# Second squared norms, second hidden tile and token shift in another order, in the window stage of a fused kernel

## The chip, the cores and the metric

The kernel runs on one core of one Trainium2 chip. The metric is the device time of one execution in microseconds (us). Before the change three runs took 1829.37, 1830.98 and 1825.07 us; their median is 1829.37.

## The reference

Two blocks stand behind each other on one sequence of 4096 tokens with 256 channels. The first is x + A(norm(x)) + F(norm(x)): A is a gated state-space convolution, F two layers of windowed attention with a feed-forward part. The second is a recurrent block (a running weighted mean) beside a dense product. The change touches F alone, whose layer is, cut to what matters:

```
h = shift_token(x)                      # the upper half of the channels comes from the token before
q, k, v = split(h @ wqkv)               # 8 heads of 64
q = l2norm(q) * q_scale ; k = l2norm(k) * k_scale
q, k = rotary_xpos(q, k)                # x * cos * scale + rotate_half(x) * sin * scale
o = local_attention(q, k, v)            # windows of 128, keys of the window and the one before, softmax
x = x + o @ wo
h = layernorm(shift_token(x)) * lg + lb
a, g = split(h @ w1 + b1)               # 682 channels each
x = x + (a * gelu(g)) @ w2 + b2
```

The program computes in f32 with products of split bf16 parts: each f32 factor is kept as a high and a low bf16 part, and a product is three matmuls (lines 98 to 100).

## The kernel before

The stage is `stage_windows`. A turn is one chunk of 512 tokens in one layer: 8 chunks times 2 layers make 16 turns, n = 0 to 15, and they run as two loops with unrolled turns between (turn 7, turn 15). Every engine has its own program, an order written out by hand; the engines meet in counting semaphores: `now(engine, signal, turn, k)` waits until the k-th event of that turn. A waiting instruction holds everything behind it on its engine.

A turn has two halves. In the attention there are 16 units, a unit being one window of 128 tokens and one pair of heads. TensorE makes scores for two units at a time (a round, `scores`, line 1478; round d holds units 2d and 2d + 1), VectorE masks them and takes the row maximum (`mask_and_top`, 1779), ScalarE makes the exponentials and their sums (`softmax`, 2006), VectorE inverts the sums (`invert_sums`, 1787), GpSimd norms the probabilities (`norm_probs`, 2114), TensorE turns them over (`turn_probs`, 1496), VectorE copies the turned ones of the even units and ScalarE those of the odd ones (`copy_turned`, 1793 and 2013), and TensorE weighs the values (`weigh_values`, 1512). In iteration d TensorE's order is: scores of round d, turning of units 2d - 3 and 2d - 2, weighing of units 2d - 5 and 2d - 4. So the scores of round d + 2 stand behind the turning of unit 2d. Rounds 0 and 1 are made during the feed-forward half of the turn before. VectorE's loop also holds the result of the turn before (`add_result`, 1881) in iteration 3, and the token shift of the next chunk: `shift_high` (1680, 1684) at the start of iteration 5 and `shift_low` (1689) at the start of iteration 7. The shift is first read by the value products of the next chunk at the end of the attention.

In the feed-forward half the queries and keys of the next chunk are made beside it. TensorE projects eight tiles (j = 0 to 7); ScalarE copies each (`raw`, 1966) and squares it (`raw2`, kept in `end_loads`, 1967). `sum_squares(n + 1, 0)` and `(n + 1, 1)` (1451) add the squares of the first and of the last four tiles with f32 matmuls; the second writes bank 3 and needs all eight squares. ScalarE takes the logarithm and the exponential of the sums (`rk`, 1973 and 1976), and `spread_norms` (1462) spreads the result over the partitions. The feed-forward product of tile j has a gate half (bank 2 + j % 2) and a linear half (bank 4 + j % 2), six matmuls each; ScalarE makes the gelu of the gate (`ge`, 2057), VectorE multiplies (`hidden_tile`, 1860), ScalarE rounds to bf16 (`wide`, 2050), GpSimd subtracts for the low part (`split_hidden`, 2122). Banks 2 to 5 are the banks of the eight projected tiles too, so the first products wait until ScalarE has read them. In `feed_forward`, with a next chunk, tile 0 is gate, second squared norms, linear; tile 1 is gate (after the logarithm has read bank 3), linear, then `spread_norms`. Between them VectorE runs the rotation of the next queries and keys (`with_cosines` 1704, `with_sines` 1710, `rotate` 1716, `scale_unit` 1725 and 1728) in the order written in `queries_and_keys_and_feed_forward`.

Of the kernel before, what the change touches and what calls it, by code (L numbers as in the profile page):

```python
# [42 lines left out]
FF = 682  # L43
# [1071 lines left out]
def stage_windows(nc, a, m, sem):  # L1115
# [6 lines left out]
    UNITS = SUB * PAIRS  # L1122
# [9 lines left out]
    with ExitStack() as ctx:  # L1132
# [94 lines left out]
        raw_ready = signal("raw_ready", 2 * PAIRS)  # L1227
# [4 lines left out]
        rk_ready = signal("rk_ready", 2 * 2)  # L1232
# [43 lines left out]
        def now(eng, signal, turn, k=None):  # L1276
            eng.wait_ge(signal.sem, signal.at(turn, k))
# [130 lines left out]
        def _(pe):  # L1408
# [38 lines left out]
            def sum_squares(n, half):  # L1447

                now(pe, raw2_ready, n, 4 * half + 4)
                for t in range(4):  # L1450
                    last = mm(ps[32 * t:32 * t + 32, norm_bank(half), :], pairs[:, is_key(t), HEAD - 16:HEAD + 16],
                              raw2[:, 4 * half + t, :], start=True, stop=True)
                last.then_inc(ss_done.sem, 1)
# [100 lines left out]
            def feed_forward(n, layer, next_made):  # L1554
# [10 lines left out]
                for j in range(FFT - 1):  # L1565
                    if j >= 2:
                        now(pe, ge_ready, n, j - 1)
                    elif next_made is not None:
                        if j == 0:
                            now(pe, raw_ready, next_made, 5)  # L1570
                            now(pe, raw2_ready, next_made, 5)
                        else:
                            now(pe, rk_ready, next_made, 3)
                    for bank, first, done in ((2 + j % 2, FF, g_done), (4 + j % 2, 0, a_done)):
                        if j < 2 and bank >= 4 and next_made is not None:
                            if j == 0:
                                sum_squares(next_made, 1)
                            now(pe, raw_ready, next_made, 7 + j)
                            now(pe, raw2_ready, next_made, 7 + j)
                        if j >= 2 and bank >= 4:  # L1580
                            now(pe, hidden_ready, n, j - 1)
                        at = first + j * P
                        up_product(bank, lambda r, kt: w1[:, r, kt, at:at + P], first=(at == FF)).then_inc(done.sem, 1)
                    if j == 1 and next_made is not None:
                        spread_norms(next_made, 1)
                now(pe, hidden_ready, n, FFT - 2)
# [80 lines left out]
        def _(dve):  # L1667
# [73 lines left out]
            def queries_and_keys_and_feed_forward(n):  # L1741

                sum_squares(n)
                with_cosines(n + 1, 1)
                rotate(n + 1, 0)
                scale_centred(n)
                with_sines(n + 1, 1)
                split_normed(n)
                rotate(n + 1, 1)
                now(dve, carried, n + 1)  # L1750
                scale_unit(n + 1, 0)
                scale_unit(n + 1, 1)
                with_cosines(n + 1, 2)
                hidden_tile(n, 0)
                with_sines(n + 1, 2)
                with_cosines(n + 1, 3)
                hidden_tile(n, 1)
                rotate(n + 1, 2)
                hidden_tile(n, 2)
                with_sines(n + 1, 3)  # L1760
                hidden_tile(n, 3)
                scale_unit(n + 1, 2)
                rotate(n + 1, 3)
                hidden_tile(n, 4)
                last_hidden_tile(n)
                scale_unit(n + 1, 3)
                last_low_part(n)

            def attend(n, next_chunk=None, next_layer=None, last_chunk=None, first=False):
# [29 lines left out]
                                    oT[:, HI, :, w * P:(w + 1) * P], ALU.subtract).then_inc(ot_ready.sem, 1)  # L1799

                for u in range(UNITS + 7):
                    if u == 5 and next_chunk is not None:
                        shift_high(n + 1, next_chunk, next_layer)
                    if u == 7 and next_chunk is not None:
                        shift_low(n + 1, next_chunk)
                    if u < UNITS:
                        mask_and_top(u)
                    if 1 <= u <= UNITS:
                        invert_sums(u - 1)
                    if u == 3 and last_chunk is not None:  # L1810
                        add_result(n - 1, last_chunk)
                    if 3 <= u < UNITS + 3 and (u - 3) % 2 == 0:
                        copy_turned(u - 3)
                    if u >= 10 and (u - 10) % PAIRS == 0:
                        split_output((u - 10) // PAIRS)
# [125 lines left out]
        def _(act):  # L1941
# [56 lines left out]
            def attend(n, next_made):  # L1998
# [19 lines left out]
                        .then_inc(oT_hi.sem, 1)  # L2018

                for u in range(UNITS + 5):  # L2020
                    if u < UNITS:
                        softmax(u)
                    if 3 <= u < UNITS + 3 and (u - 3) % 2 == 1:
                        copy_turned(u - 3)
                    if u == UNITS + 4 and next_made is not None:
                        values(next_made, 0, n)
                        values(next_made, 1, n)
                    if u >= 8 and (u - 8) % PAIRS == 0:
                        copy_output((u - 8) // PAIRS)
# [611 lines left out]
```

## Time and profile before

| | |
|---|---|
| median of three runs | 1829.37 us (1825.07 to 1830.98) |
| profiled execution, its own time | 1826.03 us |
| its span, first to last instruction | 1824.3 us |
| busy TensorE, weight loads, VectorE, ScalarE, GpSimd | 1638.1, 882.0, 1272.1, 1110.1, 588.0 us |
| window stage | from about 374 to 1612 us of the span |
| mean granted TensorE clock | 0.974 of full speed |

A busy share is an average over the whole span. A row in order of time gives the start in the span, the duration, engine, line, operation, output and inputs, a count of merged instructions, and in square brackets how long the engine sat idle before it and what ended that. Matmuls are pipelined: their start times are spaced closer than their durations. The same holds, by about 0.1 us, for VectorE and ScalarE.

### The profile page before, as it was taken

What the parts mean: (1) busy time and instruction counts of PE and PEld (TensorE: products, weight loads), DVE (VectorE), ACT (ScalarE), POOL (GpSimd) and SP (SyncE); (2) the same over time, 40 slices, a digit from 0 to 9 for tenths busy, and PEclk for the clock granted to TensorE, in tenths of its full rate; (3) what the DMA queues carried; (4) which work ended last, traced back from release to release, by engine and by line L of the source; (5) the groups of instructions that cost most, each with busy time, mean ns of one, the idle gap of its engine ahead of it and who ended that gap; (6) DMA issues with size and microseconds to landing.
All of it is one profiled execution on the core that took longest, in us unless ns stands there. A gap on an engine that the chain in (4) does not pass through costs nothing. (4 is left out here: it accounts for less than half of the span.)

```text
span 1824.3 us, 35020 instructions
## 1 busy us (share of the span) xinstructions
PE 1638.1 (90%) x11012; PEld 882.0 (48%) x11128; DVE 1272.1 (70%) x2814; ACT 1110.1 (61%) x2406; POOL 588.0 (32%) x791
## 2 busy tenths in 40 slices
PE   3569999969999999999999999999999999778996
PEld 2534444425445454454554545545455454434665
DVE  8744454356867869678686786867868678439996
ACT  4824343446767667676676667766677567437773
POOL 0537575603314234142341423414224142310000
PEclk9889999989999999999999999999999999899998
DMA  3741313150221312213132321221211212410200
GB/s 102 203 134 53 105 52 99 48 124 20 55 46 23 69 23 46 46 23 69 23 82 58 83 64 23 46 46 34 58 28 41 46 34 74 82 35 23 69 25 35
DMA packets 77302, 107.13 MB, mean 59 GB/s; under 512 B 10856, under 2 KB 52920, under 8 KB 76984
## 3 DMA queue, kind: packets, MB, share of 16 engines
q1 hardware_dynamic: 75064, 102.16, 22.1%
q0 software_dynamic: 2176, 4.19, 1.3%
q8 instruction: 32, 0.52, 0.1%
q14 instruction: 30, 0.25, 0.0%
HBM read 57.70 MB, written 14.90 MB: 40 GB/s over the span
## 5 line engine op out<-in xcount | busy, mean ns | idle before, releaser
L2114 POOL TENSOR_SCALAR norm_work<-norm_work,inv_sums 128x256 f32<-128x256 f32 x512 | 257.4, 515 | 222.1 <-DVE inv_sums L1787 221.3
L2006 ACT ACTIVATE norm_work<-masked,neg_top 128x256 f32<-128x256 f32 x512 | 255.1, 500 | 87.7 <-DVE neg_top L1779 76.7
L2122 POOL TENSOR_TENSOR wide<-hidden,wide 128x512 bf16<-128x512 f32 x80 | 108.4, 1355 | 559.9 <-ACT wide L2050 559.9
L1779 DVE CUSTOM_DVE_ANT_0 masked<-banks,mask 128x256 f32<-128x256 f32 x496 | 188.2, 419 | 20.4 <-PE banks L1478 13.4
L1496 PE MATMUL banks<-ident,norm_work 128*128 128x128 f32 x1024 | 154.6, 283 | 25.3 <-POOL norm_work L2114 15.9
L100 PE MATMUL banks<-oT,layer_parts 128*128 128x512 bf16 x448 | 170.8, 381 | 0.8
L99 PE MATMUL banks<-oT,layer_parts 128*128 128x512 bf16 x432 | 164.7, 381 | 5.4 <-issue 2.1
L98 PE MATMUL banks<-oT,layer_parts 128*128 128x512 bf16 x432 | 165.0, 382 | 3.9 <-DVE oT L1852 3.9
L1496 PEld LDWEIGHTS banks<-ident,norm_work 128*128 128x128 f32 x1024 | 110.9, 141 | 76.5 <-POOL norm_work L2114 29.5
L1512 PE MATMUL banks<-wide,V 128*64 128x128 f32 x2048 | 140.1, 279 | 0.0
L1704 DVE TENSOR_TENSOR with_cos<-raw,rope 128x1024 f32<-128x1024 f32 x64 | 92.5, 1446 | 58.9 <-ACT raw L1966 58.9
L1512 PEld LDWEIGHTS banks<-wide,V 128*64 128x64 f32 x2048 | 109.2, 136 | 25.2 <-issue 25.1
L1478 PE MATMUL banks<-kT,q_hat 64*64 64x192 f32 x2048 | 114.8, 340 | 3.5 <-DVE kT L1728 3.5
L1095 POOL TENSOR_TENSOR hankel<-hg,hankel 128x512 bf16<-128x512 f32 x64 | 77.0, 1204 | 95.8 <-ACT hankel L1027 95.8
L98 PE MATMUL banks<-shifted,layer_parts 128*128 128x512 bf16 x255 | 97.3, 382 | 10.9 <-DVE shifted L1689 10.0
L1710 DVE TENSOR_TENSOR halves_swapped<-halves_swapped,rope 128x1024 f32<-128x1024 f32 x64 | 82.5, 1290 | 31.5 <-DMA halves_swapped<-raw 31.5
L1793 DVE COPY wide<-banks 128x512 f32<-128x512 f32 x128 | 87.5, 683 | 18.8 <-PE banks L1512 18.1
L99 PE MATMUL banks<-shifted,layer_parts 128*128 128x512 bf16 x256 | 97.6, 381 | 0.2 <-issue 0.2
L2006 ACT ACTIVATION_READ_ACCUMULATOR norm_work<-masked,neg_top 128x1 f32 x512 | 96.1, 188 | 0.0
L1950 ACT ACTIVATE V<-banks 128x512 f32<-128x512 f32 x64 | 38.1, 596 | 95.2 <-PE banks L100 93.2
L100 PE MATMUL banks<-shifted,layer_parts 128*128 128x512 bf16 x240 | 91.7, 382 | 0.0
L1716 DVE TENSOR_TENSOR with_cos<-with_cos,halves_swapped 128x1024 f32<-128x1024 f32 x64 | 90.1, 1411 | 0.0
(332 smaller groups left out, 3554.0 us busy)
## 6 DMA issues: line engine op xcount, KB each, us to landing
halves_swapped<-raw SPq DMA_DIRECT2D x256, 128.0 KB, 2.3
rope<-in_rope SPq DMA_DIRECT2D x64, 256.0 KB, 4.6
late<-in_weights SPq DMA_DIRECT2D x16, 523.0 KB, 5.3
next_layer<-late SPq DMA_DIRECT2D x16, 261.5 KB, 3.9
tk_x<-in_x SPq DMA_DIRECT2D x8, 512.0 KB, 4.4
layer_parts<-lags SPq DMA_DIRECT2D x8, 512.0 KB, 7.9
gate_branch<-ACC SPq DMA_DIRECT2D x8, 512.0 KB, 3.2
end_loads<-in_x SPq DMA_DIRECT2D x8, 512.0 KB, 3.9
```

Source lines behind the costliest of these rows:

```text
L98: nc.tensor.matmul(out, w(HI), x(HI), start=start, stop=False)
L99: nc.tensor.matmul(out, w(LO), x(HI), start=False, stop=False)
L100: return nc.tensor.matmul(out, w(HI), x(LO), start=False, stop=stop)
L1478: last = mm(ps[queries, score_bank(d, e), i * 2 * WINDOW + keys.start:i * 2 * WINDOW + keys.stop], q_hat[rows, p, w * P + queries.start:w ...
L1496: last = turn_over(ps[:, 4 + u % 2, at:at + P], probs[:, u % (DEEP + 1), e, b * P:(b + 1) * P], m["ident"][:, :])
L1512: last = mm(ps[e * HEAD:(e + 1) * HEAD, 6 + w % 2, p * P:(p + 1) * P], V[:, w + b, h * HEAD:(h + 1) * HEAD], probsT[:, u % DEEP, e, b, :], ...
L1704: v.tensor_tensor(with_cos[:, slots(g), :], raw[:, slots(g), :], table(2 * (g % 2)), ALU.mult)\
L1716: v.tensor_tensor(with_cos[:, slots(g), :], with_cos[:, slots(g), :], halves_swapped[:, slots(g), :], ALU.add)\
L1779: v.tensor_tensor_reduce(masked(u, e), ps[:, bank, at:at + 2 * WINDOW], mask_first[:, :] if first and w == 0 else mask[:, :], 1.0, -MASKED ...
L2006: f(probs[:, u % (DEEP + 1), e, :], masked(u, e), ACT.Exp, scale=-1.0, bias=neg_top[:, u % DEEP, e:e + 1], accum_out=sums[:, w, h:h + 1]). ...
L2114: g.tensor_scalar(probs[:, u % (DEEP + 1), e, :], probs[:, u % (DEEP + 1), e, :], inv_sums[:, w, 2 * p + e:2 * p + e + 1], 1.0, ALU.mult, ...
L2122: g.tensor_tensor(hh[:, LO, j, :], hidden[:, j % 2, :], hh[:, HI, j, :], ALU.subtract)\
```

## The change

Four orders change; nothing is computed otherwise. (1) TensorE, `feed_forward`: the second squared norms go behind the first linear product, and of tile 1 the linear product goes ahead of the gate product. Each product keeps the waits of its bank (`bank + 3` is the count of projected tiles that must have been read); the wait for the logarithm stands at the second gate product, which writes bank 3. The exchange of tile 1's halves also holds in the last turn, which has no next chunk. (2) VectorE: hidden tile 1 goes ahead of the cosines of group 3. (3) VectorE, attention: the high shift moves from the start of iteration 5 to behind the inverse sums in iteration 6, the low shift from the start of iteration 7 to behind the inverse sums in iteration 8; these iterations hold no copy of turned probabilities. (4) ScalarE, attention: the copy of unit 1 goes ahead of the exponentials of unit 4 instead of behind them.

```
@@ feed_forward (TensorE)
                 for j in range(FFT - 1):
                     if j >= 2:
                         now(pe, ge_ready, n, j - 1)
-                    elif next_made is not None:
-                        if j == 0:
-                            now(pe, raw_ready, next_made, 5)
-                            now(pe, raw2_ready, next_made, 5)
-                        else:
-                            now(pe, rk_ready, next_made, 3)
-                    for bank, first, done in ((2 + j % 2, FF, g_done), (4 + j % 2, 0, a_done)):
-                        if j < 2 and bank >= 4 and next_made is not None:
-                            if j == 0:
-                                sum_squares(next_made, 1)
-                            now(pe, raw_ready, next_made, 7 + j)
-                            now(pe, raw2_ready, next_made, 7 + j)
+                    gate, linear = (2 + j % 2, FF, g_done), (4 + j % 2, 0, a_done)
+                    for bank, first, done in (linear, gate) if j == 1 else (gate, linear):
+                        if j < 2 and next_made is not None:
+                            if j == 1 and bank < 4:
+                                now(pe, rk_ready, next_made, 3)
+                            now(pe, raw_ready, next_made, bank + 3)
+                            now(pe, raw2_ready, next_made, bank + 3)
                         if j >= 2 and bank >= 4:
                             now(pe, hidden_ready, n, j - 1)
                         at = first + j * P
                         up_product(bank, lambda r, kt: w1[:, r, kt, at:at + P], first=(at == FF)).then_inc(done.sem, 1)
+                    if j == 0 and next_made is not None:
+                        sum_squares(next_made, 1)
                     if j == 1 and next_made is not None:
                         spread_norms(next_made, 1)
@@ queries_and_keys_and_feed_forward (VectorE)
                 with_sines(n + 1, 2)
+                hidden_tile(n, 1)
                 with_cosines(n + 1, 3)
-                hidden_tile(n, 1)
                 rotate(n + 1, 2)
@@ attend (VectorE)
                 for u in range(UNITS + 7):
-                    if u == 5 and next_chunk is not None:
-                        shift_high(n + 1, next_chunk, next_layer)
-                    if u == 7 and next_chunk is not None:
-                        shift_low(n + 1, next_chunk)
                     if u < UNITS:
                         mask_and_top(u)
                     if 1 <= u <= UNITS:
                         invert_sums(u - 1)
+                    if u == 6 and next_chunk is not None:
+                        shift_high(n + 1, next_chunk, next_layer)
+                    if u == 8 and next_chunk is not None:
+                        shift_low(n + 1, next_chunk)
@@ attend (ScalarE)
                 for u in range(UNITS + 5):
+                    if u == 4:
+                        copy_turned(1)
                     if u < UNITS:
                         softmax(u)
-                    if 3 <= u < UNITS + 3 and (u - 3) % 2 == 1:
+                    if 4 < u < UNITS + 3 and (u - 3) % 2 == 1:
                         copy_turned(u - 3)
```

## Rows read from the trace of the kernel before

**Rows 1.** Table by stretch, one turn: engines' busy us (instructions), PEclk, DMA share, GB/s
```profile
676.26:751.85 75.59, 72.17 (x548) 37.85 (x553) 56.91 (x131) 50.86 (x119) 24.09 (x39) 1.00 0.19 42
```
**Rows 2.** Order of time, TensorE, feed-forward half of turn 3
```profile
687.94 0.38 PE L100 MATMUL banks<-oT,layer_parts 128*128 128x512 bf16 x1
689.32 1.07 PE L1451 MATMUL banks<-end_loads,pairs 128*32 128x512 f32 x8 [1.00 <-ACT end_loads L1967]
690.32 0.39 PE L98 MATMUL banks<-oT,layer_parts 128*128 128x512 bf16 x1
...
694.00 0.38 PE L100 MATMUL banks<-oT,layer_parts 128*128 128x512 bf16 x1
694.31 1.14 PE L1462 MATMUL banks<-rk,spread 32*128 32x512 f32 x8
```
**Rows 3.** Order of time, ScalarE, the same stretch
```profile
687.61 0.60 ACT L1967 ACTIVATE end_loads<-banks 128x512 f32<-128x512 f32 x1
...
688.65 0.61 ACT L1967 ACTIVATE end_loads<-banks 128x512 f32<-128x512 f32 x1
690.45 0.69 ACT L1973 ACTIVATE rk<-banks,consts 128x512 f32<-128x512 f32 x1 [1.19 <-PE banks L1451]
```
**Rows 4.** Order of time, VectorE, feed-forward half to the first masked unit
```profile
693.93 0.75 DVE L1860 SCALAR_TENSOR_TENSOR hidden<-banks,ff_cols,ge 128x512 f32<-128x512 f32 x1 [1.96 <-ACT ge L2057]
694.60 1.22 DVE L1710 TENSOR_TENSOR halves_swapped<-halves_swapped,rope 128x1024 f32<-128x1024 f32 x1
695.73 2.18 DVE L1704 TENSOR_TENSOR with_cos<-raw,rope 128x1024 f32<-128x1024 f32 x1
697.83 0.74 DVE L1860 SCALAR_TENSOR_TENSOR hidden<-banks,ff_cols,ge 128x512 f32<-128x512 f32 x1
...
705.51 0.74 DVE L1860 SCALAR_TENSOR_TENSOR hidden<-banks,ff_cols,ge 128x512 f32<-128x512 f32 x1
...
709.03 0.42 DVE L1779 CUSTOM_DVE_ANT_0 masked<-banks,mask 128x256 f32<-128x256 f32 x1
```
**Rows 5.** Order of time, GpSimd, the first subtraction of the turn
```profile
695.43 1.40 POOL L2122 TENSOR_TENSOR wide<-hidden,wide 128x512 bf16<-128x512 f32 x1 [29.58 <-ACT wide L2050]
```
**Rows 6.** One line, GpSimd's subtraction: shortest/median/longest ns, first and last start
```profile
L2122 POOL TENSOR_TENSOR wide<-hidden,wide x80: 1149/1399/1724, 468.7 to 1604.6; 128x512 bf16<-128x512 f32 x80
```
**Rows 7.** Order of time, VectorE, start of the attention of turn 4
```profile
714.50 0.68 DVE L1793 COPY wide<-banks 128x512 f32<-128x512 f32 x1
715.30 0.42 DVE L1779 CUSTOM_DVE_ANT_0 masked<-banks,mask 128x256 f32<-128x256 f32 x1
...
719.40 1.20 DVE L1689 TENSOR_TENSOR shifted<-XT,shifted 128x1024 bf16<-128x1024 bf16 x1
720.52 0.41 DVE L1779 CUSTOM_DVE_ANT_0 masked<-banks,mask 128x256 f32<-128x256 f32 x1
```
**Rows 8.** Order of time, TensorE, the same attention: units 3 and 4, rounds 4 and 6
```profile
718.05 0.63 PE L1496 MATMUL banks<-ident,norm_work 128*128 128x128 f32 x4 [0.58 <-ACT wide L2013]
719.40 0.65 PE L1496 MATMUL banks<-ident,norm_work 128*128 128x128 f32 x4 [0.72 <-POOL norm_work L2114]
...
721.00 0.88 PE L1478 MATMUL banks<-kT,q_hat 64*64 64x192 f32 x16
...
727.18 0.88 PE L1478 MATMUL banks<-kT,q_hat 64*64 64x192 f32 x16
```
**Rows 9.** Order of time, TensorE, rounds 4 and 6 of the last turn
```profile
1549.98 0.88 PE L1478 MATMUL banks<-kT,q_hat 64*64 64x192 f32 x16
...
1556.02 0.88 PE L1478 MATMUL banks<-kT,q_hat 64*64 64x192 f32 x16
```
**Rows 10.** Order of time, VectorE, last turn: mask of unit 4, inverse sums of unit 8
```profile
1545.08 0.42 DVE L1779 CUSTOM_DVE_ANT_0 masked<-banks,mask 128x256 f32<-128x256 f32 x1
...
1553.05 0.17 DVE L1787 RECIPROCAL inv_sums<-sums 128x2 f32<-128x2 f32 x1 [0.41 <-ACT norm_work L2006]
```
**Rows 11.** Order of time, VectorE, first hidden tile of turn 7
```profile
995.76 0.75 DVE L1860 SCALAR_TENSOR_TENSOR hidden<-banks,ff_cols,ge 128x512 f32<-128x512 f32 x1 [1.02 <-ACT ge L2057]
```

## The prediction

> **What bounds the kernel now.** I read the table by stretch first, then the chronological rows of TensorE, then those of the engines that release it. The edits all lie in the window stage, whose 16 turns repeat; I take the stretch from 676.26 to 751.85 us, the feed-forward half of turn 3 and the attention of turn 4, as the pattern of a turn. In it the table has TensorE busy 72.17 of 75.59 us at a granted clock of 1.00 [rows 1]: no clock is to be won, and about 3.4 us of idle at most. In the order of time its longest hole is the wait of 1.00 us before the squared norms (line 1451), for ScalarE's square of the eighth query/key tile [rows 2]. The other holes stand at the start of the attention: 0.58 us, ended by ScalarE's copy of turned probabilities, and 0.72 us, ended by GpSimd's norming [rows 8]. The reader is to see that the two places are joined by VectorE: its rows run from the first hidden tile at 693.93 to the first masked unit at 709.03 almost without a wait [rows 4], and that unit starts the attention.
>
> **Squared norms behind the first linear product.** From 690.32 to 694.00 lie 17 steps between matmuls, so one step takes 0.216 us and a product of six 1.30 us; a switch from bf16 to f32 costs 0.31 instead of 0.216 (694.00 to 694.31); the norms themselves take 1.00 us (689.32 to 690.32) [rows 2]. Before, the gate product issues its last step until 687.94 + 0.22 = 688.16, and the norms start at 689.32, which is 0.06 after ScalarE's last square (688.65 + 0.61) [rows 3]. After, the linear product needs only the seventh tile, squared at 687.61 + 0.60 = 688.21 [rows 3]: it runs from 688.27 to 689.57. The norms start at 689.57 + 0.09 = 689.66, 0.34 us later than before. The second linear product (to 691.96) covers the logarithm on ScalarE, which starts 0.06 us behind the norms' end (689.32 + 1.07 to 690.45 before [rows 2, 3]), so at 690.79, and is read out by about 691.5; so the second gate product waits for nothing (to 693.26), spread_norms starts at 693.35 instead of 694.31 [rows 2]. TensorE is 0.96 us ahead there. The price: logarithm, exponential, table load and first gelu all move by 0.34 us, and with them the first hidden tile on VectorE, which has waited 1.96 us for exactly that gelu [rows 4]: 694.27.
>
> **Second hidden tile ahead of the last cosines.** The same VectorE work in another order. What changes is where it meets GpSimd. The last cosines took 2.18 us [rows 4] beside GpSimd's subtraction, which took 1.40 us [rows 5]: one waits for the other. The shortest of the 80 such subtractions took 1.15 us [rows 6]. After, the second hidden tile starts at 694.27 + 0.67 + 1.13 = 696.07 instead of 697.83 [rows 4]; without this move TensorE's fourth linear product, due at 698.32, would wait for a tile ready at 698.17 + 0.74 = 698.9. From the first to the fifth hidden tile VectorE ran 705.51 - 693.93 = 11.58 us; four hidden tiles at 0.67 and six wide instructions at 1.13, each from its start to the next (693.93 to 694.60 to 695.73) are 9.46, so it lost 2.12 us to GpSimd, 0.97 of them in the cosines (697.83 - 695.73 - 1.13) [rows 4]. GpSimd's subtraction is ready 1.50 us behind the start of its hidden tile (693.93 to 695.43 [rows 4, 5]). After: the first is ready at 695.77, waits for the sines until 696.02 and runs to 697.17, so the cosines, next at 696.74, end their step at 698.15 (0.28 lost). The second, ready at 697.57, waits for the cosines, runs from 698.23 to 699.38, and the rotation behind them ends its step only at 700.35 (1.07 lost). The third meets nothing; the fourth runs from 703.65 to 704.80 and costs the last rotation 0.73. Together 2.08 instead of 2.12: the chain keeps its length, and the 0.34 us of its start stand at its end as +0.30: fifth hidden tile 705.81, first masked unit 709.33 instead of 709.03 [rows 4]. TensorE's lead shrinks on the way, since its fifth linear and its last product wait for the third and fourth hidden tiles (about 701.1 and 702.9), to about 0.2 us.
> That the waiting GpSimd is served before VectorE's next instruction is what the row of the cosines shows once. The Trainium skill (SBUF — State Buffer, section "SBUF: two separate sides") states it as a rule: the port pair that the two engines share is an exclusive lock, whoever starts first holds it for the whole instruction. By that rule the rotation waits and the lateness is +0.30; without it VectorE's next instruction could go first, which is a rival below.
>
> **Token shift and the ScalarE copy.** The high shift went ahead of masking unit 5, the low shift (719.40, with 1.12 us until the next instruction) ahead of unit 7 [rows 7]; both move one or two units back, to behind the inverse sums of units 5 and 7. The trace has a turn without them, the last. There the scores of round 4 start 1549.98 - 1545.08 = 4.90 us behind the mask of unit 4 and those of round 6 another 6.04 us later [rows 9, 10]; in the pattern it is 721.00 - 715.30 = 5.70 and 727.18 - 721.00 = 6.18 us [rows 7, 8]. So both shifts together cost 11.88 - 10.94 = 0.94 us a turn, which is the most that moving them can bring. In the new order the high shift lies behind what releases round 4, so 4.90 holds. The low shift falls between the inverse sums of unit 7 and the mask of unit 9, ahead of the inverse sums of unit 8, on which round 6 depends. In the last turn VectorE had 0.41 us of waiting there [rows 10]; 1.12 - 0.41 = 0.71 us is therefore put onto round 6. The bounds are 0 and 1.12; I take 0.71.
> Mask of unit 4: VectorE's copy of turned probabilities began at 714.50 and takes 0.68, so it could have begun at 715.18 and waited until 715.30 for the scores [rows 7]; now 715.18 + 0.30 = 715.48, since the scores come with TensorE's lead of 0.2. Round 4: 715.48 + 4.90 = 720.38; round 6: 720.38 + 6.04 + 0.71 = 727.13, against 727.18. The turn ends 0.05 us earlier.
> The ScalarE copy of unit 1 moves ahead of the exponentials of unit 4. It ends the 0.58 us hole [rows 8], but the 0.72 us hole behind it is ended by norming unit 4, which hangs on the mask of unit 4 alone, so TensorE waits there instead. I count it 0; its bounds are 0 and -0.58, and if ScalarE is held up by it, +0.1. The shift's readers come some 10 us later, so its own lateness costs nothing.
>
> **The sum.** 14 turns like the pattern times -0.05 is -0.7 us. Turn 7, at the change of layers, differs: its gate product comes late (VectorE waited for the exchanged halves), the norms did not wait, and the first hidden tile there waited 1.02 us for the gelu [rows 11]. There the linear product in front delays the norms by its whole 1.30 us, some +1.0 us once. The last turn has no next chunk; exchanging its second products I count 0 (a bound of 0.7 us, one gelu). Together about 0: 1826.0 us for the profiled execution, whose span is 1824.3. The median of the three runs is 1829.4, so 3.3 us above it; I predict 1829 us.
>
> **Rivals.** A change below 0.3% (5.5 us, 0.37 us a turn) can't be told from none.
> - VectorE goes first. If the rotation isn't held by GpSimd it saves 1.07 us and gives back some 0.4 at later meetings: first masked unit 0.37 us earlier than before, mask of unit 4 at 714.81, round 6 at 714.81 + 4.90 + 6.04 + 0.71 = 726.46, -0.72 us a turn, 14 turns: 1819 us. Against it: the 2.18 us row.
> - The low shift hides. If it falls wholly into waits, round 6 starts at 715.48 + 10.94 = 726.42, -0.76 us: 1819 us. For it: VectorE has a wait in nearly every second unit; against it: none of them is 1.12 us long.
> - Slower: the late second norms become the turn's bound. If the delay of 0.34 us grows by another meeting with GpSimd until the first masked unit comes 0.65 us late, and the low shift costs its full 1.12 us, round 6 starts at 715.18 + 0.65 + 4.90 + 6.04 + 1.12 = 727.89, +0.71 us a turn: 1839 us. For it: VectorE's stretch has no slack between the gelu and the mask [rows 4], and TensorE's 0.96 us lead is worth nothing if that unit is late. It decides (+0.37 us a turn) from 0.3 us of lateness at the first masked unit if the shift costs its full price, from 0.7 us if it costs 0.71.
> - The plain reading, both the 1.00 us hole and the shifts won, would be about -1.9 us a turn. The rows exclude it: the first is taken back by VectorE's later start.
>
> **How the numbers follow.** Forecast 0.42 (own range 1824 to 1834), VectorE first 0.17, hidden shift 0.18, slower 0.23. Hence faster 0.35, within 0.3% 0.42, slower 0.23. The range runs from both shifts won whole (14 times 0.94, 13 us: 1815) to the slower case, 1839.
>
> **What would show it.** Right: no wait before line 1451 in the feed-forward, the third gate product about 1 us earlier, the first hidden tile 0.3 us later against the turn's start, a rotation of about 2.2 us on VectorE in place of long cosines, the wait at unit 4 gone or short, and a new wait of TensorE at unit 8; turns 75.5 us apart as now. Wrong: turns under 75.1 or over 75.9 us, or the first masked unit earlier than now.

## The result and the profile after

20 runs of the changed kernel took 1830.1 us at the median (1827.8 to 1834.87), 20 runs of the kernel before 1826.63 us (1824.73 to 1831.83). The ratio is 1.0018, 95% interval 1.0009 to 1.0026: the change made the kernel slower by 1.6 to 4.7 us. That is less than the 0.3% which I had called the limit of what can be told, but with 20 runs each it was told. The profiled execution took 1827.8 us, its span is 1826.0 us at a granted clock of 0.973 (before 1824.3 at 0.974).

Table by stretch of after, one turn of layer 1 and one of layer 2 (columns as in [rows 1]):
```profile
675.82:751.33 75.51, 73.63 (x553) 37.60 (x552) 56.52 (x131) 50.73 (x120) 24.11 (x39) 1.00 0.19 42
1054.80:1130.31 75.51, 73.65 (x553) 37.60 (x552) 56.37 (x131) 50.46 (x119) 24.14 (x39) 1.00 0.19 42
```
The same of before, a turn of layer 2, which I had not looked at when I predicted:
```profile
1054.40:1129.73 75.33, 72.16 (x547) 37.84 (x552) 56.65 (x131) 49.98 (x119) 24.22 (x39) 1.00 0.19 42
```
Here is the result of the turns in three rows. A turn of layer 1 fell from 75.59 us [rows 1] to 75.51, one of layer 2 rose from 75.33 to 75.51. Before, the two layers did the same work at two speeds; after, at one.

In the feed-forward half, TensorE after, in order of time (answers to [rows 2]):
```profile
687.49 0.38 PE L98 MATMUL banks<-oT,layer_parts 128*128 128x512 bf16 x1
...
688.88 1.06 PE L1451 MATMUL banks<-end_loads,pairs 128*32 128x512 f32 x8
689.88 0.39 PE L98 MATMUL banks<-oT,layer_parts 128*128 128x512 bf16 x1
...
692.57 1.14 PE L1462 MATMUL banks<-rk,spread 32*128 32x512 f32 x8
693.64 0.39 PE L98 MATMUL banks<-oT,layer_parts 128*128 128x512 bf16 x1
...
702.09 0.39 PE L98 MATMUL banks<-oT,w_last 128*128 128x512 bf16 x1 [0.33 <-DVE hidden L1857]
```
ScalarE after (answers to [rows 3]):
```profile
687.80 0.61 ACT L1964 ACTIVATE end_loads<-banks 128x512 f32<-128x512 f32 x1
690.01 0.69 ACT L1970 ACTIVATE rk<-banks,consts 128x512 f32<-128x512 f32 x1 [1.60 <-PE banks L1451]
```
VectorE after (answers to [rows 4]):
```profile
693.49 0.75 DVE L1857 SCALAR_TENSOR_TENSOR hidden<-banks,ff_cols,ge 128x512 f32<-128x512 f32 x1 [2.38 <-ACT ge L2056]
...
695.29 0.75 DVE L1857 SCALAR_TENSOR_TENSOR hidden<-banks,ff_cols,ge 128x512 f32<-128x512 f32 x1
695.95 1.53 DVE L1701 TENSOR_TENSOR with_cos<-raw,rope 128x1024 f32<-128x1024 f32 x1
697.40 2.18 DVE L1713 TENSOR_TENSOR with_cos<-with_cos,halves_swapped 128x1024 f32<-128x1024 f32 x1
...
708.46 0.42 DVE L1776 CUSTOM_DVE_ANT_0 masked<-banks,mask 128x256 f32<-128x256 f32 x1
```
The hole before the norms is gone, and VectorE's hole before the first hidden tile grew from 1.96 to 2.38 us: a part of the wait is now on another engine. The norms start 0.47 us behind the last square (687.80 + 0.61 = 688.41), before 0.06. The 2.18 us have moved from the cosines to the rotation.

In the attention, TensorE after (answers to [rows 8]: units 3 and 4, round 4, unit 6, round 6):
```profile
716.61 0.66 PE L1496 MATMUL banks<-ident,norm_work 128*128 128x128 f32 x4
717.92 0.65 PE L1496 MATMUL banks<-ident,norm_work 128*128 128x128 f32 x4 [0.66 <-POOL norm_work L2113]
719.52 0.88 PE L1478 MATMUL banks<-kT,q_hat 64*64 64x192 f32 x16
...
721.28 0.65 PE L1496 MATMUL banks<-ident,norm_work 128*128 128x128 f32 x4 [0.29 <-POOL norm_work L2113]
...
726.27 0.88 PE L1478 MATMUL banks<-kT,q_hat 64*64 64x192 f32 x16
```
VectorE after, mask of unit 4 and the shifts in their new places (answers to [rows 7]):
```profile
714.49 0.41 DVE L1776 CUSTOM_DVE_ANT_0 masked<-banks,mask 128x256 f32<-128x256 f32 x1
...
718.32 0.95 DVE L1681 CAST shifted<-XT 128x1024 bf16 x1
...
721.43 1.20 DVE L1686 TENSOR_TENSOR shifted<-XT,shifted 128x1024 bf16<-128x1024 bf16 x1
```
The wait for ScalarE's copy before unit 3 is gone; the one for unit 4's norming stayed (0.66 us, before 0.72). From the mask of unit 4 to round 4 it is 5.03 us (before 5.70), from there to round 6 6.75 us (before 6.18). The forecast wait of TensorE at unit 8 came:
```profile
724.66 0.65 PE L1496 MATMUL banks<-ident,norm_work 128*128 128x128 f32 x4 [0.31 <-POOL norm_work L2113]
```

The two speeds of before lie at the high shift. VectorE before, the CAST of a turn in layer 1 and in layer 2:
```profile
716.43 0.95 DVE L1684 CAST shifted<-XT 128x1024 bf16 x1
...
1094.23 0.70 DVE L1684 CAST shifted<-XT 128x1024 bf16 x1
```
GpSimd before, the norming beside each:
```profile
716.35 1.36 POOL L2114 TENSOR_SCALAR norm_work<-norm_work,inv_sums 128x256 f32<-128x256 f32 x2 [1.98 <-DVE inv_sums L1787]
...
1094.16 1.48 POOL L2114 TENSOR_SCALAR norm_work<-norm_work,inv_sums 128x256 f32<-128x256 f32 x2 [1.98 <-DVE inv_sums L1787]
```
GpSimd starts 0.08 us ahead of the CAST in the one, 0.07 us in the other. In layer 1 VectorE is held (0.95 us), in layer 2 it is not (0.70 us). GpSimd's pair is held in both, 1.36 and 1.48 us where it takes 0.93 us alone. Layer 2's shift has one wait more in its code, but that does not show here: the small instruction ahead of the CAST follows the inverse sum by 0.08 us in both layers. The Trainium skill (SBUF — State Buffer, section "SBUF: two separate sides") says that whoever starts first holds the port pair; the trace agrees that one of them waits, but not that the recorded start tells which.

Before, the 0.25 us stand in the way of round 4. In layer 2 of before, the mask of unit 4 and rounds 4 and 6 of the same turn:
```profile
1093.10 0.42 DVE L1779 CUSTOM_DVE_ANT_0 masked<-banks,mask 128x256 f32<-128x256 f32 x1
...
1098.55 0.88 PE L1478 MATMUL banks<-kT,q_hat 64*64 64x192 f32 x16
...
1104.73 0.88 PE L1478 MATMUL banks<-kT,q_hat 64*64 64x192 f32 x16
```
Round 4 starts 5.45 us behind the mask of unit 4 (layer 1: 5.70), round 6 6.18 us later in both layers. After, layer 2's CAST is still the faster one, but VectorE then waits with the mask of unit 8 for the scores of round 4:
```profile
1247.77 0.70 DVE L1681 CAST shifted<-XT 128x1024 bf16 x1
...
1250.13 0.43 DVE L1776 CUSTOM_DVE_ANT_0 masked<-banks,mask 128x256 f32<-128x256 f32 x1 [0.31 <-PE banks L1478]
```
That mask starts 6.17 us behind the mask of unit 4 in layer 1 and 6.18 us in layer 2, so whether the CAST is held no longer matters. Round 4 starts at 5.03 and 5.04 us, round 6 6.75 and 6.74 us later. From the mask of unit 4 to round 6 layer 1 gained 0.10 us (11.88 to 11.78), layer 2 lost 0.15 (11.63 to 11.78): the low shift costs both the same, and layer 2 had less to win from the high one.

### The profile page after: what moved, and what is told of

The parts are those of the page before. It is cut to its first block and busy times, and to the rows that moved or that the text cites. A ratio compares the mean times of both kernels' runs of the same rounds, so it can differ in the third digit from the quotient of the medians.

```text
span 1826.0 us, 35165 instructions
## 1 busy us (share of the span) xinstructions
PE 1665.8 (91%) x11128; PEld 881.2 (48%) x11128; DVE 1265.6 (69%) x2814; ACT 1110.2 (61%) x2406; POOL 586.8 (32%) x791
## 5 line engine op out<-in xcount | busy, mean ns | idle before, releaser
L1496 PE MATMUL banks<-ident,norm_work 128*128 128x128 f32 x1024 | 158.9, 283 | 25.6 <-POOL norm_work L2113 23.2
L98 PE MATMUL banks<-oT,layer_parts 128*128 128x512 bf16 x448 | 171.0, 382 | 6.7 <-DVE oT L1849 4.6
L100 PE MATMUL banks<-oT,layer_parts 128*128 128x512 bf16 x448 | 170.3, 380 | 0.0
L99 PE MATMUL banks<-oT,layer_parts 128*128 128x512 bf16 x448 | 170.3, 380 | 0.0
L1701 DVE TENSOR_TENSOR with_cos<-raw,rope 128x1024 f32<-128x1024 f32 x64 | 82.6, 1291 | 58.9 <-ACT raw L1963 58.9
L98 PE MATMUL banks<-shifted,layer_parts 128*128 128x512 bf16 x256 | 97.6, 381 | 9.9 <-DVE shifted L1686 9.9
L1713 DVE TENSOR_TENSOR with_cos<-with_cos,halves_swapped 128x1024 f32<-128x1024 f32 x64 | 102.7, 1608 | 0.0
L1707 DVE TENSOR_TENSOR halves_swapped<-halves_swapped,rope 128x1024 f32<-128x1024 f32 x64 | 77.9, 1217 | 30.9 <-DMA halves_swapped<-raw 30.9
L100 PE MATMUL banks<-shifted,layer_parts 128*128 128x512 bf16 x256 | 97.8, 382 | 0.0
L99 PE MATMUL banks<-shifted,layer_parts 128*128 128x512 bf16 x256 | 97.6, 381 | 0.0
```

The source lines that it names most:

```text
L98: nc.tensor.matmul(out, w(HI), x(HI), start=start, stop=False)
L99: nc.tensor.matmul(out, w(LO), x(HI), start=False, stop=False)
L100: return nc.tensor.matmul(out, w(HI), x(LO), start=False, stop=stop)
L1496: last = turn_over(ps[:, 4 + u % 2, at:at + P], probs[:, u % (DEEP + 1), e, b * P:(b + 1) * P], m["ident"][:, :])
L1713: v.tensor_tensor(with_cos[:, slots(g), :], with_cos[:, slots(g), :], halves_swapped[:, slots(g), :], ALU.add)\
```

## The experiments

A turn falls into four pieces, each read from VectorE's rows: first hidden tile to first masked unit (a), on to the mask of unit 4 (b), on to that of unit 15 (c; layer 1 / layer 2), on to the next first hidden tile (d). "14 turns" runs from the first hidden tile of turn 0 to that of turn 14. All in us; each ratio is to the runs of before on the same chip.

| kernel | turn, layer 1 / 2 | a | b | c | d | 14 turns | median | ratio |
|---|---|---|---|---|---|---|---|---|
| before | 75.58 / 75.33 | 15.10 | 6.26 | 17.66 / 17.41 | 36.56 | 1056.63 | 1826.63 | |
| after | 75.51 / 75.51 | 14.97 | 6.03 | 17.54 / 17.54 | 36.97 | 1058.16 | 1830.1 | 1.0018 (1.0009–1.0026) |
| e1 | 75.62 / 75.37 | 14.96 | 6.03 | 17.65 / 17.40 | 36.98 | 1057.71 | 1827.03 | 1.0000 (0.999–1.001) |
| e2 | 75.63 / 75.37 | 14.97 | 6.03 | 17.65 / 17.40 | 36.97 | 1058.14 | 1827.24 | 1.0002 (0.9992–1.0012) |
| e3 | 75.56 / 76.02 | 15.10 | 6.26 | 17.63 / 18.08 | 36.57 | 1060.93 | 1831.43 | 1.0024 (1.0014–1.0035) |
| e4 | 75.50 / 75.49 | 15.10 | 6.26 | 17.56 / 17.56 | 36.57 | 1057.56 | 1828.13 | 1.0007 (0.9996–1.0018) |
| e5 | 75.53 / 75.52 | 14.97 | 6.03 | 17.54 / 17.55 | 36.98 | 1058.89 | 1830.35 | 1.0016 (1.0007–1.0026) |
| e6 | 75.57 / 75.56 | 15.10 | 6.26 | 17.63 / 17.63 | 36.57 | 1058.37 | 1828.73 | 1.0006 (0.9995–1.0017) |
| e7 | 75.72 / 75.70 | 15.10 | 6.26 | 17.79 / 17.78 | 36.56 | 1059.91 | 1829.79 | 1.0017 (1.0007–1.0027) |
| e8 | 75.22 / 74.98 | 14.96 | 6.03 | 17.66 / 17.41 | 36.57 | 1051.91 | 1823.15 | 0.9979 (0.9968–0.999) |
| e9 | 74.96 / 74.96 | 14.95 | 6.22 | 17.03 / 17.03 | 36.76 | 1049.14 | 1819.54 | 0.996 (0.9944–0.9976) |
| e10 | 74.75 / 74.75 | 14.95 | 6.03 | 17.01 / 17.01 | 36.76 | 1046.61 | 1816.39 | 0.9941 (0.9925–0.9956) |
| e11 | 74.74 / 74.74 | 14.96 | 6.03 | 17.00 / 17.00 | 36.76 | 1046.72 | 1818.65 | 0.9948 (0.9931–0.9964) |
| e12 | 74.76 / 74.75 | 14.96 | 6.03 | 17.01 / 17.01 | 36.76 | 1047.03 | 1818.03 | 0.995 (0.9934–0.9966) |
| e13 | 75.53 / 75.54 | 14.97 | 6.03 | 17.56 / 17.56 | 36.98 | 1058.03 | 1828.7 | 1.0007 (0.9997–1.0018) |
| e14 | 75.13 / 75.13 | 14.97 | 6.03 | 17.55 / 17.55 | 36.57 | 1053.20 | 1823.28 | 0.9986 (0.9977–0.9995) |
| e15 | 75.59 / 75.34 | 15.10 | 6.26 | 17.66 / 17.41 | 36.56 | 1056.59 | 1826.59 (one run) | |

**The parts by themselves (e1 to e4).** Each kernel is the one before with the hunks of the diff named.

> Only TensorE's new order in the feed-forward (norms behind the first linear product, tile 1's halves exchanged); VectorE and ScalarE as before. The distance from one turn's first hidden tile to the next was 75.58 us (layer 1) and 75.33 us (layer 2) before, 75.51 us in both after. Late norms (my theory): the first hidden tile starts 0.34 us later behind the turn's start, nothing gives it back, so 75.9 and 75.65 us, turn 7 some 0.9 us longer; 14 turns make about +5 us, 1831.5 us. Early gate (rival): TensorE's 0.96 us are worth something once VectorE's order is the old one; turns of 75.2 us or less, 1823 us. Neither (rival): the new order costs nothing and the difference of the two kernels lies outside the window stage, 75.58 and 75.33 us, 1826.6 us.

> TensorE's new order and the second hidden tile ahead of the last cosines; attention as before. Late norms (my theory): the first hidden tile is 0.34 us late, the stretch from it to the first masked unit is 0.13 us shorter (14.97 instead of 15.10 as after the change), so 75.8 and 75.55 us a turn, some +4 us, 1830.5 us: slower than before by about as much as the whole change. Shift is the loser (rival): the feed-forward part alone is even or a gain, 75.5 and 75.3 us, 1826 us, and the attention edits bring the loss.

> Only the two shifts move, to behind the inverse sums of units 5 and 7; all else as before. Trade (my theory): from the mask of unit 4 to the scores of round 6 the turn loses 0.10 us in layer 1 and gains 0.05 to 0.15 us in layer 2, where the high shift was not held by GpSimd before; 75.48 and 75.45 us a turn, 1827 us. Shift is the loser (rival): the low shift's 1.2 us land on round 6 in both layers, over 75.9 us a turn, 1830 us or more. Shift is the winner: 75.1 and 75.0 us, 1821 us.

> Both shifts and ScalarE's copy of unit 1 ahead of unit 4's exponentials; feed-forward as before. After the change the mask of unit 4 starts 6.03 us behind the first masked unit, before 6.27 us. If the earlier copy on ScalarE is what shortens that (my theory), the turn is 0.24 us shorter than with the shifts alone: 75.25 and 75.2 us, 1823.5 us, the fastest of the four. If TensorE's earlier scores shorten it (rival), 6.27 us stays and the time is that of the shifts alone, 75.5 and 75.45 us, 1827 us.

The pieces add up. TensorE's new order alone (e1) costs 0.42 us in d and gives back 0.14 in a and 0.23 in b: nearly nothing a turn, and no longer time that the runs can tell. My expectation that nothing is given back was wrong, and so was the idea that ScalarE's copy makes b shorter: e1 has the 6.03 us without that copy, e4 has the copy and 6.26. The hidden tile's move (e2) changes no piece. The shifts' move alone (e3) takes 0.03 us off c in layer 1 and puts 0.67 onto it in layer 2, where I had expected 0.05 to 0.15; with ScalarE's copy (e4) c is 17.56 us in both. That is the change: e1's +0.04 and e4's -0.08 in layer 1 (after: -0.07), +0.04 and +0.16 in layer 2 (after: +0.18).

**Why layer 2 lost more in e3 (e6).** VectorE in e3, the inverse sum and the high shift's small first instruction, layer 1 and layer 2:
```profile
719.48 0.17 DVE L1787 RECIPROCAL inv_sums<-sums 128x2 f32<-128x2 f32 x1
719.69 0.23 DVE L1680 TENSOR_SCALAR shifted<-shifted,starts 128x2 bf16<-128x2 bf16 x1
...
1325.57 0.17 DVE L1787 RECIPROCAL inv_sums<-sums 128x2 f32<-128x2 f32 x1
1326.02 0.42 DVE L1680 TENSOR_SCALAR shifted<-shifted,starts 128x2 bf16<-128x2 bf16 x1 [0.28 <-issue]
```
GpSimd in e3, the norming beside them:
```profile
719.85 1.36 POOL L2114 TENSOR_SCALAR norm_work<-norm_work,inv_sums 128x256 f32<-128x256 f32 x2 [0.67 <-DVE inv_sums L1787]
...
1325.94 0.93 POOL L2114 TENSOR_SCALAR norm_work<-norm_work,inv_sums 128x256 f32<-128x256 f32 x2 [0.67 <-DVE inv_sums L1787]
```
In layer 2 the shift has one more wait (for the result of eight turns ago), long fulfilled. VectorE stands 0.28 us without work ahead of the small instruction, and in that gap GpSimd starts. The edit of e6, on e3:
```
+                    if u == 6 and next_chunk is not None:
+                        shift_free(n + 1, next_layer)    # the three waits of shift_high
                     if u < UNITS:
                         mask_and_top(u)
```


> The two shifts moved, as in e3_shift_only, but the three waits of the high shift stand ahead of masking unit 6 instead of at the shift itself. In e3 the high shift's small first instruction started 0.45 us behind the inverse sum in layer 2 (0.28 of it idle without a releaser) and 0.21 us behind it in layer 1, where the wait for the result of eight turns ago does not exist; in layer 2 GpSimd's norming began in that gap and VectorE was held. Issue time lets GpSimd in (my theory): without the waits between them the small instruction starts before GpSimd in both layers; layer 2's turns fall from 76.02 to 75.55 us or less, about 1828 us. Another cause of layer 2 (rival): it stays at 76.0 us, 1831 us.

VectorE in e6, the small instruction in layer 2, without the gap:
```profile
1326.24 0.23 DVE L1682 TENSOR_SCALAR shifted<-shifted,starts 128x2 bf16<-128x2 bf16 x1
```
Layer 2 fell to 75.56 us: waits that stand at the shift, though fulfilled, were the cause there. e6 moves all three; layer 1 has two of them at the shift without such a gap. In e4 the earlier copy does the same: there the inverse sum ahead of the shift does not wait, and the small instruction follows it by 0.08 us in layer 2 too (in the first turn of layer 2's loop alone 0.16 us are idle).

**The shift in pieces (e7).**
```
+                    if next_chunk is not None and u in (5, 7, 9, 11):
+                        ...    # high half 0, high half 1, low half 0, low half 1
                     if 1 <= u <= UNITS:
                         invert_sums(u - 1)
```


> The kernel before with the shift cut into four pieces (high half 0, high half 1, low half 0, low half 1) that stand in iterations 5, 7, 9 and 11 between masking and the inverse sum, where VectorE waits 0.49 us for ScalarE's sums in turns without a shift. A piece takes some 0.35 us (high) or 0.6 us (low). The pieces hide in that wait (my theory): the 0.94 us that the shifts cost in layer 1 and 0.68 in layer 2 mostly fall away; 74.8 us a turn in both layers, 1818 us. GpSimd's norming holds each piece and each piece holds the norming (rival): the cost stays, 75.5 and 75.3 us, 1826 us, or grows.

The rival held. VectorE in e7, the two high halves:
```profile
718.13 0.43 DVE L1687 CAST shifted<-XT 128x512 bf16 x1
...
720.79 0.69 DVE L1687 CAST shifted<-XT 128x512 bf16 x1
```
The second half is held for 0.26 us, and the inverse sum behind it comes late. Of the low pieces one holds a norming of GpSimd (0.97 us instead of 0.48) and one meets none. So the wait of one engine was no free place here, since the other engine used the shared port in it; what each meeting added to the 0.14 us a turn (layer 1) and 0.37 us (layer 2) was not separated.

**The norms inside the product (e8, e14).** On e1 and on after (shortened):
```
-                    if j == 0 and next_made is not None:
-                        sum_squares(next_made, 1)
 # up_product of tile 0's linear half, last k tile:
+    mm(ps[:, bank, :], w(HI), x[:, HI, kt, :], start=False, stop=False)
+    sum_squares(next_made, 1)
+    mm(ps[:, bank, :], w(LO), x[:, HI, kt, :], start=False, stop=False)
+    mm(ps[:, bank, :], w(HI), x[:, LO, kt, :], start=False, stop=True)
```


> TensorE's new order alone (as e1_norms_only), but the second squared norms stand behind four of the six matmuls of the first linear product instead of behind all six, so that they start when the eighth square is ready, at the time they had before the change. In e1 the first hidden tile came 0.42 us later behind the last masked unit, and the stretch from it to unit 4's mask became 0.37 us shorter. Late norms are the price (my theory): the 0.34 us of lateness goes and the 0.37 us stays won; 75.3 us (layer 1) and 75.0 us (layer 2) a turn, 1822.5 us. The switch inside the product costs as much as it saves (rival): 75.6 and 75.35 us as in e1, 1827 us.

> The whole change, with the second squared norms behind four of the six matmuls of the first linear product instead of behind all six, as in e8. If the lateness of the norms is what turned the change from a gain into a loss (my theory), the turns are 0.35 us shorter than after: 75.15 us in both layers, h0 of turn 14 some 1053 us behind that of turn 0, 1825.5 us, a little under before. If the moved shift already takes what an earlier start of the attention brings (rival): 75.5 us, 1830 us.

TensorE in e8:
```profile
688.49 0.38 PE L1562 MATMUL banks<-oT,layer_parts 128*128 128x512 bf16 x1
688.82 1.07 PE L1451 MATMUL banks<-end_loads,pairs 128*32 128x512 f32 x8
689.82 0.39 PE L1564 MATMUL banks<-oT,layer_parts 128*128 128x512 bf16 x1
```
Piece d is 36.57 us again and a and b keep what they had won: e8's turns are 0.35 us shorter than those of before, e14's 0.38 us shorter than those of after. Over 14 turns e14 is 5.0 us shorter than after, and its runs are faster than before. So the lateness of the norms, two matmuls of 0.216 us, was enough to make the whole change a loss: without it the change gains.

**Turn 7 and second profiles (e13, e5, e15).**

> The changed kernel, with TensorE's old order (gate, norms, linear) in turn 7 alone, the change of layers. There the exchanged halves reach VectorE late, the gate product starts late, and what stands between it and the norms delays the gelu whole. From the first hidden tile of turn 6 to that of turn 8 before took 150.97 us, after 151.82 (152.50 in the second profile of it). The linear product ahead of the norms is turn 7's extra (my theory): 150.9 us, about 1 us less in all, 1829.2 us. Turn 7's extra is another delay, such as later halves (rival): 151.8 us or more, 1830.2 us.

> The changed kernel once more, with nothing altered. The parts alone moved the first hidden tile of turn 14 against that of turn 0 by +1.1 us (norms), +1.5 (norms and tile), +0.9 (attention edits); the whole change moved it by +1.5 us (1058.16 instead of 1056.63), but its median stood 3.5 us higher. Sum of the turns (my theory): the effect is the +1.5 us of the turns, and the rest is scatter of the clock phase behind them; median some 1828.5 us here. Something behind the turns (rival): the last turn or the stage behind it runs longer in the changed kernel in most executions; the median stays 3 us or more above before, at 1830 us, and the profile again shows more than 234 us from the last turn's first hidden tile to the end.

> The kernel before once more, for a second profile of it. The turns repeat to 0.02 us (my theory): 75.58 us in layer 1, 75.33 in layer 2, GpSimd's norming first at the high shift in all turns of layer 1 and VectorE first in all of layer 2; what differs is turn 7 and the stretches ahead of the window stage and behind it. If the near tie of the two engines falls differently in each execution (rival), some turns of layer 1 take 75.33 us, as turns 3 and 6 of e8 did.

From the first hidden tile of turn 6 to that of turn 8, before took 150.97 and 150.88 us in its two profiles, after 151.82 and 152.50, e13 151.41. TensorE after, turn 7:
```profile
988.33 0.38 PE L98 MATMUL banks<-oT,layer_parts 128*128 128x512 bf16 x1 [0.54 <-DVE oT L1849]
...
991.00 1.06 PE L1451 MATMUL banks<-end_loads,pairs 128*32 128x512 f32 x8
```
The gate product starts 2.67 us ahead of the norms, since both products of tile 0 now stand before them. e13 gave back 0.4 to 1.1 us. Its piece d ahead of turn 7's first hidden tile is 36.54 us as in before (36.58), where after has 37.33 and e5 37.89; piece a of turn 7 became 0.8 us shorter, but piece b of turn 8 1.1 us longer. So the new order makes that tile late by 0.8 us (1.35 against e5), and part of what the old order wins there is lost again behind it; how much of the whole stays open, since turn 7 varies by 0.7 us between profiles of one kernel. In e5 the median repeated (1830.35 us), but not the long stretch behind: from the last turn's first hidden tile to the end 233.3 us, after 234.7. Taken from turn 14's first hidden tile, after has 300.9 and 300.7 us, before 300.5 and 300.8: what the later stage lost, the last turn had won. So the rival, something behind the turns, is not borne out, though the median that it gave came. The window stage of e5 began 6.3 us later than that of after (first hidden tile 473.22 against 466.93), after the same code. In e15 all turns but turn 7 repeated to 0.03 us, and so did the near tie.

**The shift elsewhere, and all together (e9 to e12).** VectorE waits 1.96 us for the gelu before the first hidden tile, and GpSimd is idle there. The edit, with the shift taken out of the attention for all turns but the first:
```
                 with_cosines(n + 1, 2)
+                if shift is not None:
+                    shift_high(n + 2, *shift)
+                    shift_low(n + 2, shift[0])
                 hidden_tile(n, 0)
```


> The kernel before with the shift taken out of the attention (but for that of the first turn): high and low shift for the turn after the next stand in the feed-forward half, between the third cosines and the first hidden tile, where VectorE waited 1.96 us for the gelu and GpSimd had nothing to do. They take 0.08 + 0.61 + 1.13 = 1.82 us. The shift's price in the attention is what the last turn shows (my theory): from unit 4's mask to the last masked unit 16.72 us instead of 17.66 (layer 1) and 17.40 (layer 2), the first hidden tile no later; 74.65 us a turn in both layers, some 1815.5 us. TensorE is the bound behind the shift (rival): less than half of it comes, 75.1 us a turn, 1821 us or more. The shift is late there (rival): the first hidden tile waits for VectorE, the gain goes, 1826 us.

> e9_shift_before_gelu with TensorE's order of e8_norms_in_product. If the two gains are independent (my theory), the turns are 74.3 us in both layers, since e8 took 0.35 us off a turn; 1812 us. If the shift's shorter attention already holds the bound that e8 relieved (rival), 74.65 us, 1815.5 us.

> e10_shift_and_norms with ScalarE's copy of unit 1 ahead of unit 4's exponentials. In e10 the wait of TensorE for that copy (0.50 us in the last turn of before, at the turning of unit 1) is still there. Norming unit 4 releases TensorE anyway (my theory, as in the prediction): the turning is held by GpSimd instead, 0 to -0.1 us a turn, 1811.5 us. The copy is the bound of that round (rival): -0.3 us a turn or more, 1808 us.

> e11_with_copy with the second hidden tile ahead of the last cosines. In e2 against e1 this edit moved nothing in a turn (75.62 and 75.61 us). Nothing here either (my theory): within 0.1 us a turn of e11. TensorE's earlier end of the attention makes it bind (rival): 0.2 us a turn or more, 3 us.

VectorE in e10:
```profile
689.06 0.23 DVE L1684 TENSOR_SCALAR shifted<-shifted,starts 128x2 bf16<-128x2 bf16 x1
689.44 0.70 DVE L1688 CAST shifted<-XT 128x1024 bf16 x1
690.17 1.22 DVE L1693 TENSOR_TENSOR shifted<-XT,shifted 128x1024 bf16<-128x1024 bf16 x1
691.31 0.74 DVE L1867 SCALAR_TENSOR_TENSOR hidden<-banks,ff_cols,ge 128x512 f32<-128x512 f32 x1
```
The shift runs unheld and takes 2.25 us, 0.3 more than the hole; d grew by 0.2 us. e9's turns of 74.96 us lie between its theory (74.65) and its rival (75.1): piece c falls to 17.03 us, not to the last turn's 16.72; that turn lacks the value products of a next chunk too, but which of its differences makes it shorter no run shows. e10 beats both kernels: 0.9941 of before (0.9925 to 0.9956), some 11 us. The gains are not independent: TensorE's order is worth 0.36 us a turn by itself (e8) and 0.21 on top of e9, which had won piece a already; b is what is left. Copy and hidden tile (e11, e12) change no turn.

## Why the prediction was wrong

The time, 1829 us, lies 1.1 us from the median of after, but by accident: it was made of a forecast of no change and a median of three runs (1829.37) that was 2.7 us above that of 20. The effect was +3.5 us where I forecast about 0 (-0.7 us for 14 turns and +1.0 for turn 7).

- **The sum, the step that failed.** "14 turns like the pattern times -0.05 is -0.7 us". For the pattern it was right: -0.07 us, measured in six turns of layer 1, though partly by luck: the mask of unit 4 came 0.12 us earlier and round 6 behind it 0.13 us later than forecast. But six of the 14 turns are not like it. In layer 2 of before the high shift ran unheld, so there was less to win by moving it, the low shift cost as much as in layer 1, and the change is worth +0.18. The six and six make -0.4 and +1.1 us; with turn 7 the traced turns make +1.5 us, where the prediction's own terms make +0.3. One window row of layer 2 would have shown the 75.33.
- **Turn 7** I put at +1.0 us; measured +0.85 and +1.53 in the two profiles. That the new order makes the first hidden tile late there (0.8 and 1.35 us) is shown by e13.
- **Late norms.** Forecast 0.34 us at the first hidden tile, measured 0.42 (36.56 to 36.97 and 36.98 in d), since the linear product itself started 0.14 us behind its square and not 0.06.
- **VectorE's chain.** The order of held instructions came as forecast: cosines 1.53 us, rotation 2.18, and the chain 0.13 us shorter (forecast 0.04). But the moved tile is not the reason, as e1 against e2 shows: TensorE's order alone does it. With it GpSimd's fourth subtraction starts 0.14 us earlier behind the first hidden tile (9.28 instead of 9.42 us in e1), and the last rotation takes 1.92 instead of 2.06 us. What I took as needed, the second hidden tile ahead, is worth nothing: without it (e1) TensorE does wait 0.49 us for that tile, but a and b are the same.
- **Mask of unit 4.** Forecast from the first masked unit 6.15 us, measured 6.03, by TensorE's order alone.
- **Shifts and copy.** From the mask of unit 4 to round 6 forecast 11.65 us, measured 11.78 (before 11.88). The plain split, 4.90 and 6.75, was 5.03 and 6.75: against the last turn's 6.04 us the low shift's 0.71 is right. The last turn was not a clean model of a turn without shifts: in e3, with the high shift behind all that releases round 4, the 4.90 us are 5.06, and in e9, with no shift in the attention, round 4 comes at 5.06 and round 6 at 11.25 us instead of 10.94. So the shifts cost 0.63 us a turn in layer 1 and 0.38 in layer 2, not the 0.94 of the prediction. The copy I counted 0. Its own hole indeed passed to GpSimd's norming, but with the shifts moved it is worth 0.07 us in layer 1 and 0.5 us in layer 2 (e4 against e3).
- **The rivals.** "VectorE goes first" fell with the 2.18 us rotation, "the low shift hides" with round 6 at 6.75 us. The slower one came in another form: not one late unit in every turn, but layer 2 and turn 7.

The traced turns add 1.5 us, just under the interval of the runs, and 2.3 us in e5, inside it. The profiled run of after is the fastest of its 20 (1827.8 us), so its trace need not show what a middle one does. Where the rest of the 3.5 us is, 1.9 us, if it is more than scatter, stays open. In the other kernels of the table the median's distance from before and that of the 14 turns differ by -1.2 to +1.6 us.

## What to carry to other kernels

A hole before an instruction may be the shortest way for someone else: before moving work into it, ask who waits for the instruction's result, and put in only as much as fits (four matmuls here, not six). Sum a change over every kind of turn in the trace, also those that run the same code. When work must leave a path, look for a hole where neither its engine nor the one that shares its port is wanted.

## What was not expected of the hardware

- Two engines that meet within 0.08 us can settle into different orders in two loops that do the same work, and in before each order repeats in all six turns of its loop: 0.25 us a turn between layer 1 and layer 2, in both profiles. Why each loop keeps its order is not shown. In e8 turns 3 and 6 of layer 1 took the other order (c 17.41 and 17.42 us instead of 17.67).
- A wait that is long fulfilled is not always free: in layer 2 of e3 VectorE stood 0.28 us ahead of the shift, and the port was lost in it. There the inverse sum ahead of it had itself started 0.14 us late; where it had not, in before and e4, the gap was missing but for 0.16 us in the first turn of e4's second loop.
- A small instruction is held like a large one: 128x2 elements took 0.42 us beside GpSimd (e3, layer 2), 0.21 in before, where GpSimd started behind them.
